# Three sweeps over an 8192 x 8192 matrix: blocks laid out by rows and loaded by two

**Profiler page.** How to read it: one execution, slowest core, us unless ns; L and a number is a source line. 1 busy time by engine, 2 the same in 40 slices (tenths; PEclk the granted TensorE clock), 3 DMA queues, 4 the chain that set the end, 5 groups by cost and what they waited for, 6 DMA issues and landing times.

```text
span 1679.4 us, 18517 instructions
## 1 busy us (share of the span) xinstructions
PE 1629.4 (97%) x7372; PEld 1037.6 (62%) x7372; DVE 1067.1 (64%) x1142; ACT 823.0 (49%) x879; POOL 113.8 (7%) x133
## 2 busy tenths in 40 slices
PE   9999889999999999999999999999999999999887
PEld 5444445556666777688888886556565665577332
DVE  1122334455678888788988886866666676568247
ACT  1112223344566676677777775444445454466010
POOL 0100000000011111000000000210100000000000
PEclk9999999999999999999999999999999999999999
DMA  9999999999999999799999996999999999999997
GB/s 387 421 421 421 421 421 421 422 421 420 421 421 422 420 411 364 299 361 361 369 384 374 375 382 257 391 395 413 410 421 420 422 421 421 421 421 421 421 421 301
DMA packets 94021, 668.27 MB, mean 398 GB/s; under 512 B 10480, under 2 KB 12656, under 8 KB 12912
## 3 DMA queue, kind: packets, MB, share of 16 engines
q1 hardware_dynamic: 91600, 664.97, 96.9%
q10 hardware_dynamic: 2336, 2.13, 0.4%
HBM read 664.96 MB, written 2.10 MB: 397 GB/s over the span
## 4 chain that ended last, share of the span: by engine, by line
PE 81%; DMA 11%; DVE 5%; ACT 1%; issue 1%; DVEq 0%; SPq 0%; ACTq 0%
PE acc L731 19%; PE acc L733 18%; PE acc L735 18%; DMA a_ring<-a_blocks 11%; PE acc L747 11%; PE spare L760 6%; DVE a_low L937 2%; PE spare L858 2%; PE side L760 2%; PE side L747 2%; PE turned L804 1%; PE turned L760 1%; ACT a_high L545 1%; PE spare L747 1%; DVE stat L1051 0%
## 5 line engine op out<-in xcount | busy, mean ns | idle before, releaser
L937 DVE TENSOR_TENSOR a_low<-a_ring,a_high 128x1024 fp32r<-128x1024 f32 x718 | 875.0, 1247 | 281.4 <-ACT a_high L545 264.2
L545 ACT ACTIVATE a_high<-a_ring 128x1024 fp32r<-128x1024 f32 x718 | 745.3, 1057 | 392.2 <-PE acc L735 200.4
L731 PE MATMUL acc<-a_high,operand 128*128 128x512 f32 x1436 | 571.5, 398 | 14.4 <-DVE a_low L937 14.2
L733 PE MATMUL acc<-a_low,operand 128*128 128x512 f32 x1436 | 561.6, 391 | 0.0
L735 PE MATMUL acc<-a_high,operand 128*128 128x512 f32 x1436 | 560.9, 391 | 0.0
L731 PEld LDWEIGHTS acc<-a_high,operand 128*128 128x128 f32 x1436 | 270.5, 188 | 107.6 <-DVE a_low L937 33.4
L747 PE MATMUL acc<-a_ring,raw 128*64 128x512 f32 x688 | 313.6, 601 | 5.2 <-DMA a_ring<-a_blocks 4.8
L735 PEld LDWEIGHTS acc<-a_high,operand 128*128 128x128 f32 x1436 | 270.4, 188 | 58.5
L747 PE MATMUL side<-a_ring,raw 128*64 128x512 f32 x656 | 305.9, 601 | 0.0
L733 PEld LDWEIGHTS acc<-a_low,operand 128*128 128x128 f32 x1436 | 270.4, 188 | 53.4
L747 PEld LDWEIGHTS acc<-a_ring,raw 128*64 128x64 f32 x688 | 85.5, 137 | 157.1 <-issue 138.5
(11 more groups left out here) (77 smaller groups left out, 611.4 us busy)
## 6 DMA issues: line engine op xcount, KB each, us to landing
a_ring<-a_blocks SPq DMA_DIRECT2D x631, 1024.0 KB, 14.9
a_ring<-x_halves SPq DMA_DIRECT2D x2, 1024.0 KB, 10.7
out<-total ACTq DMA_DIRECT2D x7, 256.0 KB, 9.3
a_ring<-a_blocks SPq DMA_DIRECT2D x2, 512.0 KB, 21.8
out<-total ACTq DMA_DIRECT2D x2, 128.0 KB, 1.7
sq<-weights SPq DMA_DIRECT2D x2, 64.0 KB, 3.2
bias_all<-bias ACTq DMA_DIRECT2D x1, 32.0 KB, 3.6
```

What stands on the lines that cost most here:

```text
L545: act.activation(a_high[:, n % HALVES, :], a_ring[:, b.slot, part], ACT.Copy).then_inc(s_high, 1)
L731: nc.tensor.matmul(acc[:, place, :], rounded, a_high[:, n % HALVES, part], start=first and t == 0, stop=False, skip_group_check=True)
L733: nc.tensor.matmul(acc[:, place, :], rounded, a_low[:, n % HALVES, part], start=False, stop=False, skip_group_check=True)
L937: nc.vector.tensor_tensor(a_low[:, n % HALVES, :], a_ring[:, b.slot, part], a_high[:, n % HALVES, :], ALU.subtract).then_inc(s_low, 1)
```

**Timings so far.**

| | before |
|---|---|
| median of three runs | 1680.34 us (1678.77 to 1682.22) |
| the profiled execution, its span | 1681.16 us, 1679.4 us |
| granted TensorE clock, mean | 0.994 |
| TensorE busy | 1629.4 us (97%) |
| VectorE, ScalarE busy | 1067.1 us (64%), 823.0 us (49%) |
| read from HBM, written | 664.96 MB, 2.10 MB |
| chain that ended last: TensorE, DMA, VectorE | 81%, 11%, 5% |
| block loads | 631 of 1024 KB, median 14.9 us from issue to landing |

**Reference program.**

```python
def L0(x, A, W, bias):                  # N = 8192, 64 features, W has 4 matrices
    T0, T1 = x, A @ x
    T2 = 2 * (A @ T1) - T0
    T3 = 2 * (A @ T2) - T1
    return T0 @ W[0] + T1 @ W[1] + T2 @ W[2] + T3 @ W[3] + bias
def L1(x, A):
    return 1.0 - 0.1 * x - 0.01 * sum(x * (A @ x), axis=1)
x = layernorm(x + L0(x, A, W, bias))
x = layernorm(x + L1(x, A))
```

**Modification.** The host lays the matrix out so that partition p of a block row holds all its 16 blocks one behind the other (128 KB), instead of each block being one contiguous MB. `together` marks two blocks of neighbouring columns; the plan loads such two by one DMA of 2 MB, 16 KB a partition, into slots 2k and 2k + 1 if both are free soon enough, and one block alone otherwise. The ring has twelve slots; `a_low` has no memory of its own any more but is written over the raw block in its slot, which is then held until TensorE has used it. The order of blocks within rows is changed so that twins stand side by side; y pairs are taken for two columns at a time from column 6 on; and the split blocks of columns 0 to 7 of rows 14 and 15 run within rows 3, 5, 7 and 9, on banks of their own.

```diff
-SLOTS = 10
+SLOTS = 12
+AHEAD, AHEAD_FROM = 8, 3
+BY_TWO_FROM = 6
...
+def together(one, other):
+    one.twin, other.twin = other, one
+    return [one, other]
...
+def column_pairs(j, c):
+    one, other = pair(j, c), pair(j, c + 1)
+    together(one.low, other.low)
+    together(one.high, other.high)
+    return [one, other]
...
 def down_rows(nb):
-        items = ([Block(r, c, "plain") for c in range(r + 1, nb)] + [Block(r, c, "split") for c in range(r)]
-                 + [Block(r, r, "diagonal")])
-        needs = [b.c for b in items].index(max(r - 1, 0))
-        turn_at = min(2, needs)
+        plain = [Block(r, c, "plain") for c in range(r + 1, nb)]
+        split = [Block(r, c, "split") for c in range(AHEAD if r >= nb - 2 else 0, r)]
+        beside = split.pop() if r % 2 else plain.pop(0)
+        items = by_two(plain) + by_two(split) + together(beside, Block(r, r, "diagonal"))
+        turn_at = 2 if r < nb - 2 else 1
+        columns = [c for c in range(0, AHEAD, 2) if c + 3 == r]
+        ahead = [by_two([Block(e, c, "split"), Block(e, c + 1, "split")]) for c in columns for e in (nb - 1, nb - 2)]
+        for k, blocks in enumerate(ahead):
+            items[6 + 6 * k:6 + 6 * k] = blocks
...
 def plan(nb):
-    for b, begins in loads:
-        at, i = min(free_at)
...
+            at, i = min((max(moved, free_at[i]), -free_at[i ^ 1], i) for i in range(SLOTS))[::2]
+            by_pair, two = min((max(moved, free_at[k], free_at[k + 1]), k) for k in range(0, SLOTS, 2))
+            if b.twin and id(b.twin) not in ready and by_pair < never and by_pair <= at + LOAD_US / 2:
+                load(sorted((b, b.twin), key=lambda e: e.c), (two, two + 1))
+            else:
+                load([b], (i,))
...
+        ring_at = -(-nc.sbuf_base // 32) * 32
         a_ring = sb("a_ring", [P, SLOTS, tiles * wide])
+        a_low = nc.alloc_sbuf_tensor_at("a_low", [P, SLOTS, tiles * wide], F32R, offset=ring_at)
         a_high = sb("a_high", [P, HALVES, half * wide], F32R)
-        a_low = sb("a_low", [P, HALVES, half * wide], F32R)
...
-            return {"split": s_low, "plain": s_plain, "again": s_again, "x": s_x_turned}[kind], count
+            return {"split": s_split, "plain": s_plain, "again": s_again, "x": s_x_turned}[kind], count
...
+                elif n == 2:
+                    sp.dma_start(a_ring[:, b.slot:b.slot + 2, :].rearrange("p s i -> p (s i)"),
+                                 a_blocks[b.r, :, b.c:b.c + 2].rearrange("p c t i -> p (c t i)")
+                                 ).then_inc(s_slot[b.told], 16)
...
-                nc.vector.tensor_tensor(a_low[:, n % HALVES, :], a_ring[:, b.slot, part], a_high[:, n % HALVES, :],
+                nc.vector.tensor_tensor(a_low[:, b.slot, part], a_ring[:, b.slot, part], a_high[:, n % HALVES, :],
                                         ALU.subtract).then_inc(s_low, 1)
...
-        adj.reshape(nb, wide, nb, tiles, P).transpose(0, 2, 4, 3, 1))
+        adj.reshape(nb, wide, nb, tiles, P).transpose(0, 4, 2, 3, 1))
```

More of the change, by code:

```diff
@@ L33 @@
 LONE_TURN, LONE_SIDE = 7, 6
+AHEAD, AHEAD_FROM = 8, 3
 ALONE = 10, 11
-SPLIT_US, PLAIN_US, PAIR_US, X_US = 2.8, 1.8, 3.5, 0.9
+BY_TWO_FROM = 6
+SPLIT_US, PLAIN_US, PAIR_US, X_US, LOAD_US = 2.8, 1.8, 3.5, 0.9, 2.45
 @dataclass
@@ L50 @@
     number: int = 0
+    twin: object = None
     slot: int = 0
+    told: int = 0
     landed: int = 0
     by_halves: bool = False
-    frees: object = None
     last_use: tuple = ()
@@ L61, in halves @@
         return [(self, 0)]
+@dataclass
+class Load:
+    blocks: list
+    frees: list
 @dataclass
@@ L158, in x_row, with by_two @@
         return (self.x_order + sorted(self.x_order))[n]
+def together(one, other):
+    assert one.r == other.r and abs(one.c - other.c) == 1
+    one.twin, other.twin = other, one
+    return [one, other]
+def by_two(blocks):
+    return [b for k in range(0, len(blocks) - 1, 2) for b in together(*blocks[k:k + 2])] + blocks[len(blocks) & ~1:]
 def half_of(r):
@@ L225, in diagonal @@
         return Block(r, r, "diagonal")
-    two, three, four = lower(2), lower(3), lower(4)
+    two, three, four = by_two(lower(2)), by_two(lower(3)), by_two(lower(4))
     rows = [Row(DOWN3, 2, [diagonal(2)] + two)]
@@ L234, in down3_rows @@
     for r in range(5, nb):
-        new = yielded(r - 1)
-        n_late = len(new) if r == nb - 1 else len(new) // 2
+        last = diagonal(r)
+        before = by_two(lower(r) + ([last] if r % 2 else []))[:r]
+        if r - 1 < BY_TWO_FROM:
+            new = yielded(r - 1)
+            n_late = len(new) // 2
+        elif r % 2:
+            new, n_late = [], 0
+        else:
+            new = [b for j in range(4) if r - 2 >= 2 * j + 2 for b in column_pairs(j, r - 2)]
+            new += [lone_pair(2)] if r == BY_TWO_FROM + 2 else []
+            n_late = len(new) // 4 * 2
         late, early = new[:n_late], waiting
         waiting = new[n_late:]
-        before = lower(r)
-        items = before[:2] + early + before[2:r - 1] + late[0::2] + before[r - 1:] + late[1::2] + [diagonal(r)]
+        if r - 1 < BY_TWO_FROM:
+            items = before[:2] + early + before[2:r - 1] + late[0::2] + before[r - 1:] + late[1::2] + [last]
+        else:
+            cut = r - 1 if r % 2 else r - 2
+            items = before[:2] + early + before[2:cut] + late + before[cut:] + [last]
         row = Row(DOWN3, r, items, rows[-1], turn_at=1, post_at=1, again_at=items.index(before[2]))
@@ L254, in plan @@
     p.down3 = down3_rows(nb, p.pairs[1])
[L255 to L258, removed]
+    p.closing = column_pairs(4, 10) + column_pairs(4, 12)
+    for j in range(5):
+        p.closing += column_pairs(j, nb - 2)
+    p.closing += [lone_pair(6), lone_pair(4)] + column_pairs(6, nb - 2)
+    for r in ALONE:
+        blocks = [Block(r, c, "plain") for c in range(12, nb)]
+        p.closing += by_two(blocks if r != ALONE[-1] else blocks[:2]) + (blocks[2:] if r == ALONE[-1] else [])
     p.closing[-1].by_halves = True
@@ L267, in plan @@
     n_split = n_plain = n_again = 0
-    clock, ends, loads = 0.0, {}, []
+    events = []
     def again(row):
-        nonlocal n_again, clock
-        n_again, clock = n_again + 1, clock + PLAIN_US
+        nonlocal n_again
+        n_again += 1
         row.agains = n_again
         row.diagonal.last_use = ("again", n_again)
-        ends[id(row.diagonal)] = clock
+        events.append(([row.diagonal], PLAIN_US))
     def use(b):
-        nonlocal n_split, n_plain, clock
+        nonlocal n_split, n_plain
         if b.kind == "split":
@@ L281, in use @@
             b.last_use = ("split", 2 * n_split)
-            loads.append((b, clock))
-            ends[id(b)] = clock
-            clock += SPLIT_US
+            events.append(([b], SPLIT_US))
             return
         b.number, n_plain = n_plain, n_plain + 1
-        for one in [one for one, _ in b.halves] if b.kind == "pair" else [b]:
-            if one.kind != "plain" or b.kind != "pair":
-                loads.append((one, clock))
+        blocks = [one for one, _ in b.halves]
+        for one in blocks:
             one.last_use = ("plain", n_plain)
-            ends[id(one)] = clock + (PAIR_US if b.kind == "pair" else PLAIN_US)
-        clock += PAIR_US if b.kind == "pair" else PLAIN_US
+        events.append((blocks, PAIR_US if b.kind == "pair" else PLAIN_US))
     def use_row(row, start=0):
-        nonlocal clock
         for k in range(start, len(row.items) + 1):
             for n in p.x_at.get((row.r, k), []) if row.sweep == DOWN else []:
-                clock += X_US
                 b = p.x_halves[p.x_row(n) // (nb // 2)]
                 b.last_use = ("x", n + 1)
-                ends[id(b)] = clock
+                events.append(([b], X_US))
             if row.before and row.before.sweep != UP2 and k == row.again_at:
@@ L305, in use_row @@
                 use(row.items[k])
-    p.x_order = [1, 2, 3, 4, 0] + list(range(5, nb))
+    p.x_order = [2, 3, 4, 5, 1, 0] + list(range(6, nb))
     p.x_halves = [Block(0, c, "x") for c in range(2)]
@@ L310, in plan @@
     for k in range(nb):
-        upto = p.x_order.index(min(k + 2, nb - 1)) + 1
+        upto = p.x_order.index(p.down[0].items[min(k + 1, nb - 1)].c) + 1
         p.x_at[0, k] = list(range(made, upto))
-        made = upto
+        made = max(made, upto)
     p.x_at[0, nb - 2] += [nb]
@@ L324, in plan @@
         use_row(row)
-    for at, b in zip((0, 5), p.x_halves):
-        loads.insert(at, (b, loads[at][1]))
     for b in (p.opening[0], p.down3[0].items[0], p.opening[1], p.opening[2], p.down3[1].items[0], p.pairs[0]):
@@ L334, in plan, with load @@
         use(b)
-    free_at = [(-1.0, i) for i in range(SLOTS)]
-    last_in, uses = [None] * SLOTS, [0] * SLOTS
-    for b, begins in loads:
-        at, i = min(free_at)
[L341 to L346, removed]
+    never = 1e9
+    left, free_at = {}, [0.0] * SLOTS
+    last_in, uses, ready = [None] * SLOTS, [0] * SLOTS, {}
+    for blocks, _ in events:
```

(90 more changed lines are left out.)

**Predicted.** Loads were taken to set the pace from 42 to 400 and 1200 to 1637 us, TensorE from 714 to 966 us. Savings of 5.7 + 7 + 6 = 19 us off 1680.3 gave 1662 us, 8 in 10 between 1648 and 1685.

**After the run.** The kernel now needs 5.3% more time.

The kernel took 1769.98 us (median of four runs, 1764.27 to 1774.1) against 1680.35 us: ratio 1.0533, 95% interval 1.0505 to 1.0562, slower by 90 us. The forecast was 1662 us, in a range from 1648 to 1685. The profiled execution has a span of 1766.6 us.

What follows compares the result with a forecast made beforehand.

Steps and rivals of the forecast that it cites:

- The slots cost little ... so that as much is buffered, only in steps of two: Block ring: the low halves' two blocks of memory become two slots, held until the product; cost put at almost nothing.
- 16 KB pieces give 428 GB/s instead of 421: Loads where DMA sets the pace: 16 KB pieces save 10 to 12 ns in 622, 1.6% with some blocks single.
- 5.7 us plus 6 us off in the first sweep: 42 to 400 us: 5.7 us from longer pieces, 6 us from sixteen split blocks moved forward, within TensorE's 15.7 us idle.
- 7 us off in the third sweep from the longer pieces: 1200 to 1637 us, where loads set the pace: longer pieces save 7 us in 437 us.
- more y blocks at the end count for nothing: Kernel's end: more y blocks stand there, but the loads bound it either way, so no time was counted.
- rows 128 KB apart slow the loads by 3%: All loads: partition rows 128 KB apart instead of 8 KB cost 3%, about 1704 us; any slower outcome had 0.16.

**Why the prediction was wrong.**

**The main cause.** The change made the kernel 5.3% slower because its new plan picks, among the slots that its DMA clock calls free in time, the lowest-numbered pair and not the one free longest. So a load is issued only when TensorE has just left that pair, about 5 blocks ahead on average (3 at least) instead of 8 to 10 in the first 400 us, the queue runs dry (DMA share 0.87 instead of 1.01 from 200 to 400 us) and TensorE starves and falls to a lower clock (0.93 instead of 0.98 there). With the pair free longest taken, and nothing else altered, the kernel took 1679.1 us instead of 1770.0; below this kernel is called the one with the slots mended, and the one that also loads every block by a DMA of its own is called the one with single loads. The old kernel with only its choice of slots altered, so that about 3 blocks were issued ahead for its first 240 loads, took 1910 us instead of 1680.

**The step that failed** is "The slots cost little ... so that as much is buffered, only in steps of two": the prediction put the cost of the new ring at nothing, because the memory that holds blocks is as large as before. It counted slots and not what the plan does with them. The memory was there; the rule that hands it out stood in the diff, with its `max(moved, ...)` in place of the earliest-freed slot, and was not read for what it does where the loads set the pace: there it makes all pairs alike that came free before the DMA clock, and the lowest number wins. Measured, it cost the 91 us that the altered rule brought back, in the profiled executions 83.0 us in the first sweep and 6.9 in the last.

**16 KB pieces give 428 GB/s instead of 421**, the prediction said. That was right in one stretch and too large over all. With the slots mended, and every load there by two, the DMA moved 424 GB/s from 42 to 200 us and 428 from 200 to 400 us, which is 426 over the 358 us; with single loads it moved 421 in both. That the sum met 428 so closely was in part luck: it took the small queue's time from a share of 0.4% in one digit, and any share from 0.35 to 0.45% would print so, which gives 5 to 18 ns of fixed cost a packet and some 424 to 433 GB/s, an estimate. End to end the loads by two brought nothing: 1679.1 us with them, 1676.3 us with single loads.

**5.7 us plus 6 us off in the first sweep**, for the faster loads and for the sixteen split blocks moved forward, was too large. With the slots mended the first sweep took 679.4 us instead of 683.9, so 4.5 us of 11.7, and 3.5 of these came without any load by two (680.4 us), from the new order and the two more slots, which no run separates. TensorE was busy for 663.0 us of the sweep before and 661.6 with the slots mended. It had 20.9 us of idle time to give, and 17.8 were left, partly at the start: in the first 100 us it was busy for 97.7 us before and 95.4 with the mended slots. A faster DMA beside an almost full TensorE had little to win; the forecast set its two terms against the whole idle time of the stretches in which the loads set the pace.

**7 us off in the third sweep from the longer pieces** failed also. With the slots mended the whole sweep took 654.1 us, before 652.1, and with single loads 649.7. The higher rate hardly appeared there: 424 GB/s from 1250 to 1400 us and 422 from 1400 to 1600 us with loads by two, before 421 in both. The part up to the last split product is 6.2 us shorter with loads by two and with single loads, since some of its y products now stand behind it: TensorE's busy time in the two parts goes from 538.8 and 85.6 us to 528.4 and 91.6. The end gave that back: it is 8.2 us longer than before with loads by two (119.1 against 110.9 us) and 3.8 us with single ones. So the prediction's step that more y blocks at the end count for nothing, because the loads bound the end either way, missed too. Why the twos lose 4.4 us there was not isolated; the DMA moves 363 GB/s in that part with them and 378 without.

**The strongest rival named, that rows 128 KB apart slow the loads by 3%**, had no part in it: the old kernel with the new layout alone took 1678.8 us, ratio 1.0001. The forecast range ended at 1685 us, so it left out a failure of look-ahead altogether.

**What to carry to other kernels.**

When a buffer plan is changed, count at each step of the consumer how many loads may already be issued, not how many slots there are; a late slot shows in the time from issue to landing, which should be several loads long (19.6 us for 2.49 us of transfer before, 8.6 for 4.9 after). A planner that scores slots by a modelled clock should break ties by the longest free: what the model here called free in time was, on the chip, an issue that waited, and that cost 91 us. And a faster DMA is worth at most the idle time of the other engine that is nearly full: 426 instead of 421 GB/s from 42 to 400 us moved the end of the first sweep by 1.0 us.

**What was not expected of the hardware.**

A dry queue costs TensorE twice. The first sweep before, and then after; each row has the length, the busy times of TensorE, its weight loads, VectorE, ScalarE and GpSimd, then the granted TensorE clock, the DMA share and GB/s:

```profile
0.00:683.90 683.90, 663.01 (x3078) 397.59 (x3078) 350.86 (x343) 287.43 (x307) 71.04 (x87) 0.99 1.00 410
```

```profile
0.00:762.40 762.40, 686.11 (x3077) 409.64 (x3078) 345.53 (x343) 283.50 (x307) 68.14 (x87) 0.96 0.91 371
```

TensorE's idle time grew from 20.9 to 76.3 us, and its busy time, for the same products, from 663.0 to 686.1 us, with the mean granted clock down from 0.99 to 0.96. So about 23 of the 78.5 us lost in this sweep are longer matmuls and 55 are waits.
